# A hybrid layer on one core: two of four feed-forward passes divided into pieces inside the attention's steps

**Profile.** The page is one execution under the profiler, slowest core; times in us unless marked ns, Lnnn a source line. Parts: engine busy times, 40 slices in busy tenths (PEclk is TensorE's granted clock), DMA queues, the critical chain, the costliest instruction groups (busy, mean ns, idle before and its releaser), DMA issues. The chain is left out here.

```text
span 1076.8 us, 13933 instructions
## 1 busy us (share of the span) xinstructions
PE 802.1 (74%) x4364; PEld 503.2 (47%) x4364; DVE 635.9 (59%) x2047; ACT 424.2 (39%) x1195; POOL 276.3 (26%) x752
## 2 busy tenths in 40 slices
PE   1857778699997945657748778626877777799999
PEld 0335435445645623434425445514555544454746
DVE  1646446343242369888879852488998888334233
ACT  0422323142220366633626533473675664233140
POOL 2124023121021044403413410251334343012030
PEclk9969879699998965655666689855685866889999
DMA  8000000000000000000000000000000000000000
GB/s 300 0 1 1 1 1 0 1 0 1 1 1 0 3 1 2 1 1 2 2 1 2 2 2 0 4 1 2 2 3 2 2 2 2 1 1 0 20 1 19
DMA packets 7111, 10.35 MB, mean 10 GB/s; under 512 B 1216, under 2 KB 5952, under 8 KB 7008
## 3 DMA queue, kind: packets, MB, share of 16 engines
q1 hardware_dynamic: 7008, 9.23, 2.5%
HBM read 8.13 MB, written 1.05 MB: 9 GB/s over the span
## 5 line engine op out<-in xcount | busy, mean ns | idle before, releaser
L1495 ACT ACTIVATE a_junk<-a_y,a_thr 128x516 bf16<-128x516 f32 (+3 forms) x384 | 210.9, 553 | 13.9 <-POOL a_thr L1585 9.9
L1509 ACT ACTIVATE a_prT<-ps 128x256 f32<-128x256 f32 (+3 forms) x128 | 53.4, 433 | 133.1 <-PE ps L1374 132.8
L1364 PE MATMUL ps<-a_qT,a_kT 32*128 32x128 f32 x640 | 78.7, 396 | 27.9 <-ACT a_prT L1509 27.9
L834 POOL TENSOR_TENSOR f_aT<-f_aT,f_wT 128x512 f32<-128x512 f32 x32 | 42.2, 1334 | 173.0 <-ACT f_aT L821 173.0
L1315 PE MATMUL ps<-a_kT,a_qT 32*128 32x260 f32 (+3 forms) x256 | 57.0, 722 | 38.1 <-DVE a_y L1694 28.3
L1694 DVE TENSOR_SCALAR_CACHE_REDUCE a_y<-ps,a_shift 128x260 f32<-128x260 f32 (+3 forms) x128 | 68.7, 550 | 26.4 <-PE ps L1323 12.4
L1364 PEld LDWEIGHTS ps<-a_qT,a_kT 32*128 32x128 f32 x640 | 62.5, 276 | 46.1 <-ACT a_prT L1509 40.1
L1495 ACT ACTIVATION_READ_ACCUMULATOR a_junk<-a_y,a_thr 128x1 f32 x384 | 72.7, 189 | 0.0
L1591 POOL TENSOR_SCALAR a_w<-a_c 128x4 f32<-128x4 f32 x32 | 10.3, 322 | 209.0 <-ACT a_junk L1495 209.0
L1347 PE MATMUL ps<-a_qT,a_k_end 128*16 128x128 f32 x64 | 16.4, 351 | 63.2 <-DVE a_mt L1791 63.2
L821 ACT ACTIVATE f_aT<-ps,cols 128x512 f32<-128x512 f32 x64 | 42.9, 689 | 50.2 <-PE ps L761 50.1
(11 more groups left out here) (271 smaller groups left out, 1668.3 us busy)
## 6 DMA issues: line engine op xcount, KB each, us to landing
w2a<-in_w2a SPq DMA_DIRECT2D x1, 1536.0 KB, 13.9
w_in<-in_w_in SPq DMA_DIRECT2D x1, 1288.0 KB, 8.7
x<-in_x SPq DMA_DIRECT2D x1, 1024.0 KB, 5.5
w<-in_w SPq DMA_DIRECT2D x1, 1024.0 KB, 11.3
out<-x SPq DMA_DIRECT2D x8, 128.0 KB, 1.7
w_out<-in_w_out SPq DMA_DIRECT2D x1, 512.0 KB, 9.7
b1l<-in_b1l SPq DMA_DIRECT2D x1, 512.0 KB, 12.1
wq<-in_wq SPq DMA_DIRECT2D x1, 512.0 KB, 9.1
```

Of the source, the lines that this page charges most:

```text
L1364: pe.matmul(ps[:, TB[u % 2], j * P:(j + 1) * P], kT[own, half, j * P:(j + 1) * P], qT[own, mq, t * P:(t + 1) * P], start=(j == 0), stop=Fa ...
L1495: act.activation(junk[:, n, u, 0:width(g)], y[:, g % YR, u, 0:width(g)], ACT.Sign, bias=bias(u), scale=-1.0, accum_out=out[:, g % 2, u:u + ...
```

**Timings so far.**

| what | value |
|---|---|
| median of 3 runs | 1081.25 us |
| profiled execution: its own time / its span | 1078.58 / 1076.8 us |
| mean granted TensorE clock | 0.789 of full speed |
| PE, PEld busy | 802.1, 503.2 us |
| DVE busy | 635.9 us |
| ACT busy | 424.2 us |
| POOL busy | 276.3 us |
| first feed-forward pair | about 200 to 340 us |
| attention, batch 0: projections and moments, steps | 340 to 383, 383 to 628 us |
| attention, batch 1: the same | 628 to 678, 678 to 935 us |
| second feed-forward pair | 936 to 1077 us |

**Computes.**

```python
def attn(x, ...):                       # 16 heads of 16, keys: 512 + 4 prefix keys
    scores = q @ k.T / 4, causally masked
    topk_vals, topk_idx = top_k(scores, 64)          # keep the 64 largest of each row
    out = softmax(masked to the top 64) @ v
    return out @ Wo + bo

def ffn(x, ...):                        # x: tokens x 256
    probs = softmax(x @ Wr + br)        # 8 experts
    w, idx = top_k(probs, 2)
    base_h1 = x @ W1 + b1               # 256 -> 1024, shared
    t1 = einsum('td,erd->ter', x, A1)   # rank 16 for each expert
    l1 = einsum('ter,efr->tef', t1, B1) * 2
    a = gelu(base_h1[:, None, :] + l1)
    ca = a * combine[:, :, None]        # combine: w at the chosen experts
    t2 = einsum('tef,erf->ter', ca, A2)
    l2 = einsum('ter,edr->td', t2, B2) * 2
    return ca.sum(1) @ W2 + combine.sum(-1) * b2 + l2

x = x + ssm(norm(x)); x = x + ffn(norm(x)); x = x + attn(norm(x)); x = x + ffn(norm(x))
```

**Patch.** All of it runs in one block now. The second pass (1) runs inside the steps of attention batch 0, the third pass (2: batch 0 of the second feed-forward) inside those of batch 1; its front lies in batch 1's projections and moments. One step holds one slot of a pass. Passes 1 and 2 use PSUM banks 6 and 7 alone; scores have banks 2 and 3 in place of 2 to 5, transposed scores 4 and 5. The scores of the widest groups (516 keys) no longer span two banks: those against the four prefix keys of all four heads go to a small area of bank 0, with the flags of bad rows and the turned output, in one `burst` a step that DVE empties in `exchange` at the start of its next step. Some buffers are cut or shared (`junk`, `below`, `tm`, `t2`, `o` in `xn`).

```diff
+PAIR = dict(turn=(6, 7), logits=(6, 7), index=(6, 7), weights=(6, 7), hidden=(6, 7), ranks=(6, 7), down=(6, 7))
+RUNS = [WIDE, PAIR, PAIR, WIDE]
+FRONT, LAST_SLOT = 4, 22
+def tensor_slot(F, pe, r, n):
+    half = FT // 2
...
+    elif n < FRONT + FT:
+        f = n - FRONT
+        if f:
+            F.pe_slot(pe, r, f - 1, 1)
+        F.pe_base(pe, r, f)
+        F.pe_slot(pe, r, f, 0)
+    elif n == FRONT + FT:
+        F.pe_slot(pe, r, FT - 1, 1)
+    elif n < 17:
+        s, part = divmod(n - 13, 2)
+        F.pe_ranks(pe, r, s, range(part * half, (part + 1) * half))
+    elif 18 <= n < 22:
+        F.pe_down(pe, r, n - 18)
+def scalar_slot(F, act, r, n):
...
+    elif n <= FRONT + FT:
+        f = n - FRONT
+        if f:
+            F.act_gelu(act, r, f - 1, 1)
+        if f < FT:
+            F.act_gelu(act, r, f, 0)
+def gpsimd_slot(F, pool, r, n):
+    if FRONT < n <= FRONT + FT:
+        F.pool_scale(pool, r, n - FRONT - 1)
+def vector_slot(F, dve, r, n):
...
+    elif FRONT <= n < FRONT + FT:
+        F.dve_scale(dve, r, n - FRONT)
+    elif n == FRONT + FT:
+        F.dve_bias(dve, r)
+    elif n in (14, 15):
+        F.dve_mix(dve, r, range((n - 14) * half, (n - 13) * half))
+    elif n == 16:
+        F.dve_ranks(dve, r)
+    elif 18 <= n < 22:
+        F.dve_out(dve, r, n - 18)
 # attention, all engines
-        SC, TB, HT, OB = (2, 4), (6, 7), 1, 0
+        OB, HT, SC, TB = 0, 1, (2, 3), (4, 5)
+        TURNED, TAILS, BAD = ps[:, OB, 0:P], ps[:, OB, P:P + GH * PRE], ps[0:1, OB, 2 * P:2 * P + GH + 1]
+        def slot(b, k):
+            n = k - (b * GPB - 1) + FRONT
+            return b + 1, n
 # PE: scores, and the order of a step
-                if width(g) > SEQ and us[0] >= 2:
+                if g or us[0]:
                     pe.wait_ge(s_y, g * GH + us[0])
-                elif g:
-                    pe.wait_ge(s_y, g * GH)
...
-                    first = (GH if width(k + 1) <= SEQ else 2) if mine(b, k + 1) else 0
...
+                    if ahead:
+                        scores(k + 1, (0, 1))
+                    if late:
                         across_tail(k - LAG)
                         across(k - LAG, (0, 1))
+                    if ahead:
                         scores(k + 1, (2, 3))
+                    if late:
                         across(k - LAG, (2, 3))
+                    if has_burst(b, k):
+                        burst(b, k)
+                    if late:
                         values(k - LAG, (0, 1))
                         values(k - LAG, (2, 3))
+                    tensor_slot(F, pe, *slot(b, k))
 # ACT: end of a step
                         act.wait_ge(s_thr2, k - 1)
+                        count(k - 2, lambda u: thr2[:, k % 2, u:u + 1], c2, s_c2, s_rank)
+                    scalar_slot(F, act, *slot(b, k))
 # DVE: a step
+                    if k - 1 in steps(b) and has_burst(b, k - 1):
+                        exchange(b, k - 1)
                     if mine(b, k - LAG):
                         choose(k - LAG)
                     for u in range(GH):
-                        if u == 2 and mine(b, k - 2):
-                            for stage in range(3):
-                                largest_below(k - 2, stage)
-                        if mine(b, k + 1):
-                            take_scores(k + 1, u)
                         if mine(b, k - 3):
                             find_rank(k - 3, u)
+                        if mine(b, k - LAG):
+                            mask(k - LAG, u)
+                    if mine(b, k - LAG):
+                        mask_tails(k - LAG)
+                    if mine(b, k + 1) and apart(k + 1):
+                        place_tails(k + 1)
+                    if mine(b, k + 1):
+                        take_scores(k + 1, 0)
+                        take_scores(k + 1, 1)
                     if mine(b, k - 2):
-                        largest_below(k - 2, 3)
-                    if mine(b, k - LAG - 1):
-                        normalise(k - LAG - 1)
+                        for us in ((0, 1), (2, 3)):
+                            for stage in range(4):
+                                largest_below(k - 2, us, stage)
+                    if mine(b, k + 1):
+                        take_scores(k + 1, 2)
+                        take_scores(k + 1, 3)
+                    if mine(b, k + 1) and apart(k + 1):
+                        join_tails(k + 1)
+                    r, n = slot(b, k)
+                    vector_slot(F, dve, r, n - 1)
```

More of the change, by code:

```diff
@@ L750, in pe_base @@
             pe.wait_ge(self.s_g[1], r * FT + f - n + 1)
+        elif f == 0 and self.bank(r, "hidden") == self.bank(r, "weights"):
+            pe.wait_ge(self.s_wT, r + 1)
+        elif r and self.shares(r, "hidden"):
+            pe.wait_ge(self.s_x, r * TPB)
         for k in range(KD):
@@ L762, in pe_slot, with pe_ranks @@
                   skip_group_check=True).then_inc(self.s_h[s], 1)
-    def pe_ranks(self, pe, r, s):
+    def pe_ranks(self, pe, r, s, part=range(FT)):
         T, bank = self.T, self.bank(r, "ranks")[s]
         pe.wait_ge(self.s_g[1], (r + 1) * FT)
-        for f in range(FT):
+        for f in part:
             pe.wait_ge(self.s_sc[s], r * FT + f + 1)
@@ L770, in pe_ranks @@
                              stop=(f == FT - 1))
-        last.then_inc(self.s_rk[s], 1)
+        if f == FT - 1:
+            last.then_inc(self.s_rk[s], 1)
     def pe_down(self, pe, r, t):
@@ L909, in dve_bias, with dve_mix @@
                                      self.x_tile(r, t), ALU.mult, ALU.add).then_inc(self.s_xa, 1)
-    def dve_mix(self, dve, r):
+    def dve_mix(self, dve, r, part=range(FT)):
         dve.wait_ge(self.s_rk[0], r + 1)
-        for f in range(FT):
+        for f in part:
             dve.wait_ge(self.s_sc[1], r * FT + f + 1)
@@ L930, in dve_out @@
                           ALU.add).then_inc(self.s_x, 1)
[L933 to L1057, removed]
@@ L1060, in attention, with tensor_hidden @@
-def attention(nc, T):
+WIDE = dict(turn=(0, 1), logits=(2, 3), index=(0, 1), weights=(2, 3), hidden=(4, 5, 6, 7), ranks=(4, 5), down=(0, 1))
+PAIR = dict(turn=(6, 7), logits=(6, 7), index=(6, 7), weights=(6, 7), hidden=(6, 7), ranks=(6, 7), down=(6, 7))
+RUNS = [WIDE, PAIR, PAIR, WIDE]
+FRONT, LAST_SLOT = 4, 22
+def tensor_hidden(F, pe, r):
+    for f in range(4):
+        F.pe_slot(pe, r, f, 0)
+    F.pe_slot(pe, r, 0, 1)
+    F.pe_slot(pe, r, 1, 1)
+    for f in range(4, FT):
+        F.pe_base(pe, r, f)
+        F.pe_slot(pe, r, f, 0)
+        F.pe_slot(pe, r, f - 2, 1)
+    F.pe_slot(pe, r, FT - 2, 1)
+    F.pe_slot(pe, r, FT - 1, 1)
@@ new lines, in scalar_hidden @@
+def scalar_hidden(F, act, r):
+    for f in range(4):
+        F.act_gelu(act, r, f, 0)
+    F.act_gelu(act, r, 0, 1)
+    F.act_gelu(act, r, 1, 1)
+    for f in range(4, FT):
+        F.act_gelu(act, r, f, 0)
+        F.act_gelu(act, r, f - 2, 1)
+    F.act_gelu(act, r, FT - 2, 1)
+    F.act_gelu(act, r, FT - 1, 1)
+def tensor_slot(F, pe, r, n):
+    half = FT // 2
+    if n == 0:
+        F.pe_turn(pe, r)
+    elif n == 1:
+        F.pe_logits(pe, r)
+    elif n == 2:
+        F.pe_index(pe, r)
+    elif n == 3:
+        F.pe_weights(pe, r)
+    elif n < FRONT + FT:
+        f = n - FRONT
+        if f:
+            F.pe_slot(pe, r, f - 1, 1)
+        F.pe_base(pe, r, f)
+        F.pe_slot(pe, r, f, 0)
+    elif n == FRONT + FT:
+        F.pe_slot(pe, r, FT - 1, 1)
+    elif n < 17:
[3 more added lines that the diff above has]
+        F.pe_down(pe, r, n - 18)
@@ new lines, in scalar_slot @@
+def scalar_slot(F, act, r, n):
+    if n == 0:
+        F.act_turn(act, r)
+    elif n == 1:
+        F.act_ranks_in(act, r)
+    elif n == 2:
+        F.act_index(act, r)
+        F.act_softmax(act, r)
+    elif n == 3:
+        F.act_weights(act, r)
+    elif n <= FRONT + FT:
[3 more added lines that the diff above has]
+        if f < FT:
+            F.act_gelu(act, r, f, 0)
+def gpsimd_slot(F, pool, r, n):
+    if FRONT < n <= FRONT + FT:
+        F.pool_scale(pool, r, n - FRONT - 1)
@@ new lines, in vector_slot @@
+def vector_slot(F, dve, r, n):
+    half = FT // 2
+    if n == 1:
+        F.dve_route(dve, r)
+    elif n == 2:
+        F.dve_weights(dve, r)
+        F.dve_masked(dve, r)
+    elif FRONT <= n < FRONT + FT:
[8 more added lines that the diff above has]
+        F.dve_out(dve, r, n - 18)
@@ L1069, in attention @@
+def attention(nc, T, F, out):
     with ExitStack() as ctx:
@@ L1099, in attention @@
         prod = y[:, 1, 2, 0:SEQ]
+        mom1, mom2, sd, tmp = (y[:, 2, 1, i * TPB * AH:(i + 1) * TPB * AH].rearrange("p (t h) -> p t h", t=TPB)
+                               for i in range(4))
+        gram = y[:, 2, 0, 0:KT * P].rearrange("p (m c) -> p m c", m=KT)
         mb = sb("mb", [P, 2, GH, WMAX], BF16)
@@ L1222, in few_count, with scored, apart, apart_count @@
             return sum(few_keys(i) for i in range(g + 1))
+        def scored(g):
```

(172 more changed lines are left out.)

198 lines of the change are left out of this document (105 added, 93 removed).

**Estimate beforehand.** TensorE was taken to limit the feed-forward pairs; in the attention's steps nothing was saturated, VectorE nearest its limit. 1081 - 124 + 12 + 70 = 1039 us, 8 times in 10 between 1002 and 1082.

**Outcome.** About level: a run takes 0.4% more time than it did.

The changed kernel took 1084.67 us, the median of 20 runs (1080.74 to 1089.49), against 1080.31 us before (1078.59 to 1081.74): a ratio of 1.004, 95% interval 1.0032 to 1.0049. It is 4 us slower. The profiled execution took 1084.96 us, its span is 1083.2 us, 6.4 more than before. PE was busy 840.1 us, DVE 638.6, ACT 444.3, POOL 273.1; before it was 802.1, 635.9, 424.2 and 276.3.

What follows compares the result with a forecast made beforehand.

Steps and rivals of the forecast that it cites:

- 124 us removed: Feed-forward pairs: first pair becomes one pass with the next front, 60 us go; second becomes one pass alone, 64 go.
- 12 added in batch 1's serial part: Second batch's serial part: the third pass's front and the later norm lie there, about +12 us.
- 70 in the steps: Attention steps of both batches: each takes in one pass, +35 us for each batch's steps.
- the same stretch of the second pair: Second feed-forward pair before the change: the same prefix ran from 935.9 to 1016.2 us, 80 us.
- +35 a batch: Each batch's attention steps: price for VectorE's work, TensorE's products, GELUs, table loads and handshake together, 35 us.
- cost some more: Attention steps: handshake on score tails and two score banks instead of more add time, no separate size given.
- 116 us of products at full clock: TensorE in the attention steps: a pass's products take about 58 us a batch at full clock, 3.4 a step.
- all of its 17 us a batch: VectorE in the attention steps: a pass adds about 17 us a batch, all of it taken in line.
- The 23 us priced for table loads: ScalarE in the steps: if GELU alternates with the exponentials, some 18 activation-table loads, 23 us more.
- the loop through every step: Attention steps: ranks, masks, transposed scores, exponentials and third count form a loop, so TensorE keeps 61 us of waits.
- the rival built on it: Attention steps: clock stays 0.60, 311 us instead of 245, +66 a batch, about 1101 us; any slower outcome given 0.18.

**Why the prediction was wrong.**

The forecast was 1039 us: 124 us removed, 12 added in batch 1's serial part, 70 in the steps. Measured, 1084.67.

**What goes away was sized nearly right.** The two moved passes gave 53.5 and 63.6 us, 117 in all against 124. The first pass was expected to end 80 us after its start, by the same stretch of the second pair, and took 86.5.

**The serial part was under-sized.** The third pass's front and the norms added 23 us and not 12. In batch 1's serial part TensorE did 10.2 us of front, which was counted; but its whole busy time there grew by 15.4 us, with the granted clock down from 0.99 to 0.84, and its idle time by 6.8 us, 4.2 of them waiting for a norm that before ran early beside batch 0's projections.

**The steps were the term that failed: +35 a batch was priced, +51 measured.** And the part of it that failed is the one that had no number. The price named VectorE's work, TensorE's products, the GELUs and their table loads, and said that the score-tail exchange and the lost score banks "cost some more". With all pieces taken out of the steps, the attention in its new form took 548 us of steps against 506 before: 42 us for nothing but the new form. Putting the pieces in took them to 607. The pieces themselves cost 59 us, less than the 70 that was allowed for everything. A rewritten pipeline was priced as the old one plus additions.

**Of those 42 us** the lost banks make 13: with four score banks put back, the time until a batch's first masks are finished was again what it was before the change (33.0 and 42.8 us for 33.0 and 43.7; 41.1 and 50.6 with two banks). VectorE's new order makes perhaps 7, measured with the rank search put back behind the masks, once, and no more than runs scatter. The other 22 stay open: the exchange once a step, the scores of two heads that TensorE now does between the transposed scores of narrow groups too, and TensorE's lower clock (0.59 and 0.60 for 0.62 and 0.64) are candidates that weren't tried apart.

**Of the pieces' 59 us** stand-ins that wait for no other engine made 39, added one after the other and each measured once: TensorE's products 21 (116 us of products at full clock, by the forecast's own estimate), on top of them ScalarE's GELUs and table loads about 1, on top of both VectorE's work 17 of its 33. The forecast had VectorE pay all of its 17 us a batch; it paid half. The 23 us priced for table loads were too much: next to nothing while nobody waits for them, and with the real pieces, where a load of 1.28 us stood in front of exponentials that TensorE waited for, about 3 us in the one batch where taking the loads out can be compared. The last 21 us appear only with the real dependences. Moving the GELUs behind the next step's first counts took 14 us off the steps, and TensorE's wait for the exponentials, which the real dependences had raised from 9 to 22 us, fell back to 10. So most of that is ScalarE standing in front of TensorE's piece while its own counts, and so the exponentials, wait behind. The forecast had seen the loop through every step, and the rival built on it said 1101 us, but it blamed a clock that stays low, and the clock rose from 0.62 and 0.64 to 0.74 and 0.77.

**The main cause of the measured outcome**: the 117 us from hiding two passes were paid back, 101 by the attention's steps (42 for its new form, 59 for the pieces) and 23 by serial work. In the steps VectorE, TensorE and ScalarE wait for one another in turn, and idle time of TensorE between such waits isn't free room: VectorE's wait for TensorE's scores in batch 1 was 9.6 us before, 10.2 in the new form without pieces, 33.5 with TensorE's products put in and linked to nothing, and 33.7 in the changed kernel. The products stand in TensorE's queue ahead of the scores.

The Trainium skill's page "ScalarE: Activation LUTs", section "What ACT_TABLE_LOAD costs", gives about 1283 ns for a load and about 1380 ns for a drain with it. The trace agrees with the first (1.28 us each) but not with the second, for which it leaves no time: the GELU behind the load at 830.74 us began at 832.03 and the last count before it ended at 830.72.

**What to carry to other kernels.**

When a change moves work into the idle time of a pipeline and rebuilds the pipeline to make room, price the rebuilt pipeline first, empty; here that was 42 of the 117 us at stake. An engine's idle time within a loop of waits is no free room: stand-ins of the same work on three engines that wait for nobody cost 39 us here, the real pieces 59. And in a queue that runs in order a piece belongs where its input is already there: behind other ready work, not at the end of the step that makes it; that took 14 us off the steps here and 8 off the kernel. Last, a wait in the profile is put down to what came last: idle time that the kernel before had at the same place under another name is no new wait.

**What the runs showed of the hardware.**

The granted clock followed how busy TensorE was in the steps: 0.59 and 0.60 with 186 us of work in 291 and 257 us, 0.75 and 0.79 once unlinked products were added. These products, an estimated 58 us a batch at full clock, cost the steps only 8.0 and 12.7 us. The clock was also lower in a stretch whose own work was not changed: the same 250 TensorE instructions of batch 1's serial part took 62.9 us at 0.84 in the changed kernel and 70.4 us at 0.71 in the one whose GELUs were moved, which gave away half of what its steps had gained. Within the steps too: the same 1438 TensorE instructions of batch 1's steps kept it busy 230.5 us at 0.77 in the changed kernel and 216.1 us at 0.83 in the one with a plain copy in place of GELU.

Reading the flags of bad rows in a step costs VectorE time that no busy row shows: it stood 1.20 to 1.27 us behind that in ten of 15 steps of the changed kernel's batch 1, and 0.88 to 0.95 us in 15 of 16 steps before the change.
